# Bonus sums in eight matmuls, W_o's products and split placed elsewhere, a front with earlier constants and its shift on GpSimd

**Profile.** How to read it: one execution, slowest core, us unless ns; L and a number is a source line. 1 busy time by engine, 2 the same in 40 slices (tenths; PEclk the granted TensorE clock), 3 DMA queues, 4 the chain that set the end, 5 groups by cost and what they waited for, 6 DMA issues and landing times. The chain is left out here.

```text
span 3227.6 us, 61454 instructions
## 1 busy us (share of the span) xinstructions
PE 3011.4 (93%) x22368; PEld 2350.4 (73%) x22368; DVE 1892.7 (59%) x2578; ACT 1240.5 (38%) x2109; POOL 966.1 (30%) x685
## 2 busy tenths in 40 slices
PE   5886899999999999989999769999999999889999
PEld 2231688888888888868888657777777778678887
DVE  6994654564445655565455267777777777433332
ACT  4775222232222322222222166666666666322221
POOL 1100434433333344433333122332323323022121
PEclk9997899999999999999999879999999999999999
DMA  7554634363335433353332333444444444322221
GB/s 221 187 192 158 191 120 125 123 180 121 123 122 155 147 117 123 125 152 123 122 122 84 108 119 112 131 129 133 123 135 121 138 132 127 122 95 84 85 91 65
DMA packets 332951, 418.17 MB, mean 130 GB/s; under 512 B 33761, under 2 KB 199137, under 8 KB 332737
## 3 DMA queue, kind: packets, MB, share of 16 engines
q1 hardware_dynamic: 332736, 415.04, 40.8%
HBM read 270.77 MB, written 142.61 MB: 128 GB/s over the span
## 5 line engine op out<-in xcount | busy, mean ns | idle before, releaser
L733 POOL TENSOR_TENSOR p_xx<-p_h 128x512 f32<-128x512 f32 x256 | 393.9, 1539 | 944.8 <-DVE p_prod L797 854.4
L918 PE MATMUL p_out<-p_hi,p_whi 128*128 128x512 f32 x1536 | 602.3, 392 | 15.2 <-DVE p_lo L789 12.2
L918 PE MATMUL p_out<-p_lo,p_whi 128*128 128x512 f32 x1536 | 603.0, 393 | 0.0
L918 PE MATMUL p_out<-p_hi,p_wlo 128*128 128x512 f32 x1536 | 602.0, 392 | 0.0
L797 DVE SCALAR_TENSOR_TENSOR p_prod<-p_mix,p_maa,p_xx 128x512 f32<-128x512 f32 x256 | 192.0, 750 | 633.9 <-issue 473.1
L868 ACT ACTIVATE p_stage<-p_out 128x512 f32<-128x512 f32 x256 | 153.2, 598 | 817.7 <-PE p_out L918 817.7
L1361 ACT COPY r_rbd<-r_rb 64x512 f32<-64x512 f32 x448 | 282.6, 631 | 318.5 <-DVE r_rb L1220 300.1
L1173 POOL TENSOR_TENSOR r_kb<-r_kb,r_decays 128x512 f32<-128x512 f32 x192 | 228.9, 1192 | 565.0 <-PE r_a L1530 471.3
L789 DVE TENSOR_TENSOR p_lo<-p_xf,p_hi 128x512 fp32r<-128x512 f32 x256 | 367.0, 1442 | 0.1
L918 PEld LDWEIGHTS p_out<-p_hi,p_whi 128*128 128x128 f32 x1536 | 290.1, 189 | 79.8 <-DVE p_lo L789 13.3
L918 PEld LDWEIGHTS p_out<-p_hi,p_wlo 128*128 128x128 f32 x1536 | 290.1, 189 | 64.0
(11 more groups left out here) (135 smaller groups left out, 4976.0 us busy)
## 6 DMA issues: line engine op xcount, KB each, us to landing
p_h<-hT SPq DMA_DIRECT2D x256, 256.5 KB, 2.9
p_factor<-in_factors SPq DMA_DIRECT2D x128, 256.0 KB, 2.9
n_x<-in_hidden SPq DMA_DIRECT2D x32, 512.0 KB, 6.4
hT<-n_h SPq DMA_DIRECT2D x64, 256.0 KB, 2.5
wT<-n_stage SPq DMA_DIRECT2D x64, 256.0 KB, 2.0
kT<-p_stage SPq DMA_DIRECT2D x64, 256.0 KB, 2.1
rT<-p_stage SPq DMA_DIRECT2D x64, 256.0 KB, 2.1
gT<-p_stage SPq DMA_DIRECT2D x64, 256.0 KB, 2.1
```

The source lines that it names most:

```text
L733: pool.tensor_tensor(xx[:, b % 2, :], h[:, b, 0:WIN], h[:, b, 1:WIN + 1], ALU.subtract).then_inc(xx_ready.sem, 1)
L918: mm = pe.matmul(ps_out[n % 4][:], left, right, start=b == 0 and xs is hi and ws is w_hi, stop=b == CB - 1 and xs is lo)
```

**Starting point.**

| what | before |
|---|---|
| time, median of 3 | 3231.55 us |
| profiled execution, its own time | 3229.41 us |
| its span | 3227.6 us |
| mean granted clock of TensorE | 0.973 |
| PE busy | 3011.4 us (93%) |
| DVE busy | 1892.7 us (59%) |
| ACT busy | 1240.5 us (38%) |
| POOL busy | 966.1 us (30%) |

**Computes.**

```python
x = x + attn(layernorm(x)); x = x + ffn(layernorm(x))
# attn, h = layernorm(x):
xx = shifted - h                                  # the token before, minus this token
z = tanh((h + xx * maa_x) @ w1)                   # 5 groups of 32
mix = einsum('btfd,fdc->fbtc', z, w2)
xw, xk, xv, xr, xg = (h + xx * (maa_i + mix_i))
r, k, v = xr @ W_r.T, xk @ W_k.T, xv @ W_v.T;  g = silu(xg @ W_g.T)
w = exp(-exp(tanh(xw @ dw1) @ dw2 + time_decay))
# by head and token t, S is 64x64:
out_t = r_t @ (u[:, None] * outer(k_t, v_t) + S)  # the bonus: sum over n of r*u*k, times v_t
S = outer(k_t, v_t) + w_t[:, None] * S
y = group_norm(out) * gamma + beta;  attn = (y * g) @ W_o.T
# ffn:
sum over 8 factors of (x @ factor) / sqrt(8) + bias
```

**Modification.** In the front, the constants count on two semaphores: four early loads (`vectors`), which the first slots wait for, and six later ones (`consts`), which TensorE waits for ahead of its first mix and VectorE ahead of w2's split, now in slot 9. The shift xx = h[t-1] - h[t] moves from VectorE to GpSimd, ahead of the carry. A window's statistics start one slot later. In the recurrence, the bonus sums come out with tokens on the partitions: eight matmuls with r*k as weights (128x128) and two columns of bonus each, in place of eight with 32 columns of bonus as weights and one turn of the result; ScalarE copies them once in place of three copies. The 24 W_o products of the second half lie behind levels 0, 3 and 4 in place of 0 to 4. W_o's pieces are loaded a chunk earlier, and each is split behind a level (2, 4, 5) in place of at the chunk's end.

```diff
@@ -146,7 +146,7 @@
             sem(n) for n in ("d_done", "td_ready", "out_done", "rated", "copied"))
         passed = sem("passed")
         block = ctx.enter_context(nc.Block())
-        N_CONSTS = 16 * 10
+        N_VECTORS, N_CONSTS = 16 * 4, 16 * 6
 
         def of(n):
 
@@ -158,7 +158,7 @@
 
         def norm_from(w):
 
-            return 0 if w == 1 else (w - 1) * CB - 2
+            return 0 if w == 1 else (w - 1) * CB - 1
 
         def after(eng, semaphore, count):
 
@@ -179,8 +179,8 @@
             load_x(0)
             with nc.allow_non_contiguous_dma(reason="vectors of channels"):
                 for tile, src in ((maa, maa_x), (maaw, maa_w), (bias, bias_dram)):
-                    sp.dma_start(tile[:], columns(src)).then_inc(consts, 16)
-            sp.dma_start(w1s[:], w1.rearrange("(b p) d -> p b d", p=P)).then_inc(consts, 16)
+                    sp.dma_start(tile[:], columns(src)).then_inc(vectors, 16)
+            sp.dma_start(w1s[:], w1.rearrange("(b p) d -> p b d", p=P)).then_inc(vectors, 16)
             load_x(1)
             for part in range(3):
                 sp.dma_start(w2_full[part * DMIX:(part + 1) * DMIX, :], w2_dram).then_inc(consts, 16)
@@ -243,9 +243,16 @@
         def _(pool):
             pool.wait_ge(zeroed, 3)
 
-            for n in range(NB - CB):
+            for n in range(NB):
                 w, b = of(n)
                 pool.wait_ge(h_ready, n + 1)
+                after(pool, carried, n - CB + 1)
+
+                after(pool, xf_ready, n - 2 * CB + 1)
+                pool.tensor_tensor(xx[:, w % 2, b, :], h[:, w % 2, b, 0:WIN], h[:, w % 2, b, 1:WIN + 1],
+                                   ALU.subtract).then_inc(xx_ready, 1)
+                if n >= NB - CB:
+                    continue
 
                 after(pool, xxx_ready, n - CB + 1)
                 pool.tensor_copy(h[:, 1 - w % 2, b, 0:1], h[:, w % 2, b, WIN:WIN + 1]).then_inc(carried, 1)
@@ -286,11 +293,6 @@
             def shifted(n):
                 w, b = of(n)
                 dve.wait_ge(h_ready, n + 1)
-                after(dve, carried, n - CB + 1)
-
-                after(dve, xf_ready, n - 2 * CB + 1)
-                dve.tensor_tensor(xx[:, w % 2, b, :], h[:, w % 2, b, 0:WIN], h[:, w % 2, b, 1:WIN + 1],
-                                  ALU.subtract).then_inc(xx_ready, 1)
                 dve.wait_ge(xx_ready, n + 1)
 
                 after(dve, z_done, n - 3)
@@ -322,15 +324,19 @@
                 statistics(0, j)
             aggregate(0)
             scales(0)
-            dve.wait_ge(consts, N_CONSTS)
-
-            dve.tensor_copy(w2[:], w2_full[:]).then_inc(w2_ready, 1)
-            dve.wait_ge(w2_ready, 1)
-            dve.tensor_tensor(w2[2 * DMIX:, :], w2_full[2 * DMIX:, :], w2[2 * DMIX:, :].bitcast(F32),
-                              ALU.subtract).then_inc(w2_ready, 1)
+            dve.wait_ge(vectors, N_VECTORS)
+
+            def split_w2():
+                dve.wait_ge(consts, N_CONSTS)
+                dve.tensor_copy(w2[:], w2_full[:]).then_inc(w2_ready, 1)
+                dve.wait_ge(w2_ready, 1)
+                dve.tensor_tensor(w2[2 * DMIX:, :], w2_full[2 * DMIX:, :], w2[2 * DMIX:, :].bitcast(F32),
+                                  ALU.subtract).then_inc(w2_ready, 1)
 
             for n in range(SLOTS):
                 w, b = of(n)
+                if n == CB + 1:
+                    split_w2()
                 if has(n - MIX_LAG - 1):
                     mix(n - MIX_LAG - 1)
                 if b == Z_LAG and 0 < w <= NW:
@@ -404,7 +410,7 @@
             root(0)
             for j in range(SUB):
                 normalise(0, j)
-            act.wait_ge(consts, N_CONSTS)
+            act.wait_ge(vectors, N_VECTORS)
 
             for n in range(SLOTS):
                 w, b = of(n)
@@ -454,6 +460,7 @@
                 w, b = of(n)
                 if n == 0:
                     pe.wait_ge(w2_ready, 2)
+                    pe.wait_ge(consts, N_CONSTS)
                 if b == 0:
                     pe.wait_ge(zw_loaded[w % 2], 16 * 3 * (w // 2 + 1))
                 after(pe, prod_ready, n - 1)
@@ -953,18 +960,17 @@
         sig, sem = phase.counter, phase.semaphore
         HALF = CHUNK // 2
         GB = CB // 2
-        QUAD = 32
         LOW = 6
+        SPLITS = (2, 4, 5)
 
         ident = sb("ident", [P, P])
         masks = sb("masks", [P, LOW + 2, HALF // 2], I32)
-        bonus = sb("bonus", [P, CB, QUAD])
+        bonus = sb("bonus", [P, CB, 2])
         gam, bet = sb("gam", [P, CB]), sb("bet", [P, CB])
         rb, kb, wb, vb, rbd, decays, at = shared
         gb = sb("gb", [P, CB, CHUNK])
         near = sb("near", [P, H, HALF])
         rk = sb("rk", [P, CB, CHUNK])
-        turned = sb("turned", [P, CHUNK])
         dsb = sb("dsb", [P, H])
         kt = sb("kt", [P, C])
         state = sb("state", [P, 2, CB, HEAD])
@@ -1022,7 +1028,7 @@
         kt_copied = sig("kt_copied", 2)
 
         k_done = sig("k_done", LEVELS)
-        N_CONSTS = 16 * 8
+        N_CONSTS = 16 * 6
         N_ZEROED = 5
         block = ctx.enter_context(nc.Block())
 
@@ -1069,6 +1075,10 @@
 
             return range(3 * i, min(3 * i + 3, CB)) if isinstance(i, int) and 3 * i < CB else ()
 
+        def piece_at(i, l):
+
+            return tuple(weight_pieces(i))[SPLITS.index(l):SPLITS.index(l) + 1] if l in SPLITS else ()
+
         def next_pieces(i, ahead=0):
 
             n = 3 * (i + ahead - NCH - 1) if isinstance(i, int) else -1
@@ -1096,9 +1106,7 @@
                 with nc.allow_non_contiguous_dma(reason="vectors of channels"):
                     u = faaaa.rearrange("(b j) n -> j n b", j=2)
                     for j in range(2):
-                        for half in range(2):
-                            sp.dma_start(bonus[HEAD * j:HEAD * (j + 1), GB * half:GB * half + GB, 2 * half + j],
-                                         u[j][:, GB * half:GB * half + GB]).then_inc(consts, 16)
+                        sp.dma_start(bonus[HEAD * j:HEAD * (j + 1), :, j], u[j]).then_inc(consts, 16)
                     sp.dma_start(ident[:], ident_dram).then_inc(consts, 16)
                     sp.dma_start(gam[:], columns(gamma)).then_inc(consts, 16)
                     sp.dma_start(bet[:], columns(beta)).then_inc(consts, 16)
@@ -1123,6 +1131,7 @@
             load_r(0, 0, 0)
             load_consts()
             load_v(0, 0, 0)
+            split_load(sp, weight_pieces(0))
 
             def body(i, pair, parity):
                 if has(i, 2):
@@ -1142,7 +1151,7 @@
                     load_r(i, parity, 1)
                     sp.wait_ge(s_done.sem, s_done.now(i - 1))
                     load_v(i, parity, 1)
-                split_load(sp, weight_pieces(i))
+                split_load(sp, weight_pieces(i + 1) if isinstance(i, int) else ())
                 if has(i, 4):
                     sp.wait_ge(x1_done.sem, x1_done.now(i - 4))
                     sp.dma_start(x1_dram[bass.ds((i - 4) * CHUNK, CHUNK), :], xb[:, parity]
@@ -1334,7 +1343,7 @@
                         products(i, pair, parity, 1)
                     if l == 6 and has(i, 2):
                         gate(i)
-                split_low(dve, weight_pieces(i))
+                    split_low(dve, piece_at(i, l))
                 next_low(dve, next_pieces(i))
 
             steps(dve, body)
@@ -1368,19 +1377,9 @@
 
             def copy_sums(i):
 
-                act.wait_ge(d_done.sem, d_done.now(i, 0))
-                act.wait_ge(d_done.sem, d_done.now(i - 1))
-                act.copy(turned[:], bank_of(SUMS)[:, :CHUNK]).then_inc(d_copied.sem, 1)
-
-            def copy_turned(i):
-
                 act.wait_ge(d_done.sem, d_done.now(i))
                 act.wait_ge(diag_done.sem, diag_done.now(i - 1))
-                src = bank_of(SUMS)[:, CHUNK:CHUNK + P].rearrange("p (j r) -> p j r", j=GB)
-                for half in range(2):
-                    copied = act.copy(dsb[:, H // 2 * half:H // 2 * half + H // 2].rearrange("p (j m) -> p j m", m=2),
-                                      src[:, :, 2 * half:2 * half + 2])
-                copied.then_inc(d_copied.sem, 1)
+                act.copy(dsb[:], bank_of(SUMS)[:, :H]).then_inc(d_copied.sem, 1)
 
             def spread_near(i, parity):
 
@@ -1449,18 +1448,20 @@
                     y_high(i, parity)
                 if has(i):
                     place_r(i, parity, 2)
-                    copy_turned(i)
                     place_r(i, parity, 3)
+                    split_high(act, piece_at(i, 2))
                     place_r(i, parity, 4)
                 if has(i, 1):
                     squares(i)
                 if has(i):
                     place_r(i, parity, 5)
+                    split_high(act, piece_at(i, 4))
                 if has(i, 2):
                     scale_norm(i, 0)
                     scale_norm(i, 1)
                 if has(i):
                     place_r(i, parity, 6)
+                    split_high(act, piece_at(i, 5))
```

(27 more changed lines are left out.)

**Estimate beforehand.** The prediction took VectorE to bound the front and TensorE the recurrence from level 2 on. Constants 10, shift 10, W_o's places 13 and split 8 summed to 41 us saved, giving 3191 us, range 3163 to 3224.

**Effect.** Change in run time: +0.74%.

The changed kernel took 3255.22 us (median of five runs, 3253.74 to 3257.46) against 3231.55 us for the kernel before beside it (3225.59 to 3237.58): a ratio of 1.0074, 95% interval 1.0059 to 1.009. It is slower by 24 us, outside the predicted range.

The account below looks back on a forecast made before the run.

Parts of the forecast that it names:

- The step that failed first: Recurrence, bonus sums: eight sums of full weight loads without a turn cost the same as eight narrow ones; 0 us.
- The step that failed second: Recurrence: TensorE runs without real waits from level 2 on, so its own time counts; basis of the 13 us.
- The estimate for the products themselves: Recurrence, W_o products between outputs and next level: two interruptions of 0.2 us each saved in 32 chunks, 13 us.
- That the two engines hold each other up: Front: VectorE and GpSimd seem to slow each other, one reason to credit the shift only 10 of 40 us.
- Loading the constants that the first slots need apart from the others: Front: VectorE waits 14.3 us before the first block for constants mostly needed later; loading apart gives back about 10 us.
- The shift on GpSimd: Front: moving the shift frees about 40 us of VectorE, of which only 10 us were credited.
- The split of W_o between levels: Recurrence: W_o's split stops VectorE 7.0 us between chunks, three times; spread between levels, about 8 us of 20 back.
- The rival that the prediction named, 3263 us: Front and recurrence: GpSimd holds VectorE up and TensorE's clock drops, outweighing 18 us of gains; slower 0.10.
- Its larger half: Front: GpSimd holds VectorE up by about 1.1 us a block where 0.6 is saved, 30 us over 64 blocks.
- Its other half: Recurrence: narrow sums or the new order drop TensorE's clock in every chunk, another 0.6 us in 32.

**Why the prediction was wrong.**

The main cause of the slower time is the new form of the bonus sums in the recurrence. With the old sums put back alone the kernel took 3192.8 us, 62.4 us less than the changed one (3255.2) and 1.2% less than before. About 24 us of that is the sums' own length on TensorE: so much they cost with the old places of W_o's products. The other 38 come from what they do together with the new places, in which no product with W_o lies behind levels 1 and 2 any more. Chunk lengths below are those of the second chunk of the loop's body, which has no pauses that the profile leaves unexplained; they are called undisturbed.

- **The step that failed first: eight sums with full weights, and no turn of them, were taken as even with eight narrow ones and the turn.** They are not. The old sums took 0.65 us and the turn 0.33; the new ones take 1.95 us in every chunk, on an engine that was busy 578.7 of the 600 us from 2100 to 2700 in the kernel before. Undisturbed chunks grew by 1.0 us from it (27.5 to 28.5 with W_o's places as before), and the kernel by 24.4 us (3208.33 to 3232.76). The time goes by the columns of weights: with 64 columns of weights in place of 128 the sums took 1.05 us, with 32 moving columns in place of 2 they took 1.97. The two moving columns that made the products look small saved nothing. The Trainium skill, "TensorE: Matmul & The Clock Gate", section "LDWEIGHTS (loading the stationary operand)", gives the time of a load: about the number of columns over 1.2, in ns, whatever the rows. For 16 loads of 128 columns that is 1.7 us, an estimate from that page; the trace has 1.95 for the 16 loads with their matmuls. The profile before held the price as well: the turned keys, eight loads of 128x128, took 1.09 us there, so sixteen (two for each float32 product) would be about 2 us.
- **The step that failed second: "TensorE runs without real waits from level 2 on, so its own time counts".** That was true with the products in place: with the new sums and the old places VectorE's scaling of r started 0.73 us ahead of GpSimd's scaling of k, and level 3 did not wait. The estimate for the products themselves was good: with the old sums, taking them out of levels 1 and 2 shortened undisturbed chunks from 27.5 to about 26.95 us and the kernel by 15.5 us (13 were predicted). But with the new sums the turn no longer stood between level 1 and the outputs either, level 2 came earlier against VectorE's work, and GpSimd's scaling of k, which follows level 2, started 0.07 us ahead of VectorE's scaling of r. The latter then took 1.62 us in place of 0.68, and level 3 waited 1.08 us for its result. In the kernel with old sums the order was the other way round by 0.19 us, and nothing waited. Moving one other VectorE instruction behind that scaling, with everything else as changed, took the wait away: 28.0 us in place of 29.2 for a chunk, 3233.5 us in place of 3255.2. For such a chunk the parts close: 27.5 before, plus 1.0 for the sums, less 0.5 for the places, is 28.0; the wait makes it 29.1 of the 29.2. For the kernel they close less well: the move gave back 21.7 of the 38 us, and no run settles the other 16. The granted clock fell in seven chunks of that kernel and in three with the old sums, about 17 and 6 us by the lengths of the chunks, an estimate, which would be most of it.
- **That the two engines hold each other up was seen, but in the wrong place.** The prediction feared it for the front, where VectorE would be held up by the shift on GpSimd. There the rows show little of it (the product after the shift took 797 ns in the mean, 752 before); in the recurrence it decided the time. The row of 1.57 us at 1853.58 that the prediction quoted from the kernel before shows the same collision, with GpSimd's scaling started 0.04 us ahead of it and ended 0.54 us before it:

```profile
1853.54 1.07 POOL L1173 TENSOR_TENSOR r_kb<-r_kb,r_decays 128x512 f32<-128x512 f32 x1 [2.12 <-PE r_a L1530]
```

  The engine that starts second is stretched, and which one that is depended here on 0.07 us one way and 0.19 us the other. The Trainium skill, "SBUF — State Buffer", section "SBUF: two separate sides", states it as a lock on a shared pair of ports that the first to start holds for its whole instruction, against VectorE operations with two inputs in SBUF. The trace nearly agrees: GpSimd's 1.15 us from 2468.64 ended at 2469.79, and VectorE's scaling, started at 2468.71, ended 0.54 us after that, at 2470.33, a little less than the 0.68 us that it takes undisturbed.
- **Loading the constants that the first slots need apart from the others: right.** 10 us were credited; the front's first low-rank product came 8.4 us earlier.
- **The shift on GpSimd: 10 us were credited and none came.** The last low-rank product came 8.4 us earlier (256.5 to 248.1), just as the first. So the rest of the front, with 43.9 us of work taken from VectorE, the statistics a slot later and w2's split in slot 9, took as long as before. The shift on GpSimd takes 1154 ns in place of 685, and VectorE stood idle 53.2 us in all until it was done. That fits slots bound by the way of one block through the engines and no longer by VectorE's work, but no run took the shift apart from the rest of the front.
- **The split of W_o between levels: right in kind, too low.** 8 us were predicted; in the kernel with sums and places as before, the first six chunks took 162.2 us in place of 176.9, 14.7 us. The stops of 7 us between chunks gave way to waits of about 1.7 us and pieces of 1.2. The mean granted clock in these chunks rose from 0.78 to 0.84, so part of the gain may be the clock's.
- **The rival that the prediction named, 3263 us, held in part.** Its larger half, 30 us lost in the front because GpSimd holds VectorE up, did not come; that its figure lies near the measured one is luck. Its other half was a lower clock in every chunk from the narrow sums or the new order, about 19 us. The granted clock did fall more often, the first time after a pause of 1.35 us ahead of level 0 and during the sums, as these stretches show (busy us of each engine, then PEclk, DMA share and GB/s):

```profile
2056.00:2087.00 31.00, 28.51 (x419) 24.12 (x418) 22.95 (x35) 18.63 (x35) 8.52 (x7) 1.00 0.41 124
...
2116.00:2150.00 34.00, 31.55 (x419) 26.71 (x418) 22.81 (x35) 18.45 (x35) 8.50 (x7) 0.90 0.38 113
```

  Both stretches are the first chunk of the loop's body in the changed kernel. At full clock it takes 30.7 us, with 6.8 us at the half level (1.2 GHz in place of 2.4) it takes 33.8. Six such falls between 2100 and 2700 us, against one before, cost about 13 us by the lengths of these chunks, an estimate, within the total and not beside it. All of them lie in the first chunk of the loop's body. In the one profile of each kernel, with sums and places both put back there was none, with either put back alone three, so each seems to bring some; with 32 moving columns in the sums there were still six, so it isn't the two columns. Why the clock falls in some turns of the loop and not in others was not isolated.

Without the new sums the forecast would have been near: 3191 us was predicted, and the kernel with all of the change but the sums took 3192.8. That is partly luck, since errors of its parts cancel: 24.4 us came from front and split together (28 predicted), where the shift brought 10 less and the split nearly 7 more than credited, and 15.5 from the places (13 predicted).

**What to carry to other kernels.**

Price a small matmul by the columns of its stationary side as well as of its moving side, and take the price from a row with the same weights: here eight loads of 128x128 for turned keys, 1.09 us, said what the sixteen of the sums would cost, about 2. Before work is taken out of a gap on the bounding engine, follow the other engines' chain across the gap to the next instruction that needs it, and write down the margin; 0.1 us of margin between VectorE and GpSimd is none, and the order of their first starts is worth arranging by hand. When several edits act on one loop, test them apart and together: here W_o's new places were good by 15.5 us with the old sums and bad by 22.5 with the new ones.

**What the runs showed of the hardware that was not expected.**

A scaling on VectorE took 0.68 us when it started 0.19 us before GpSimd's scaling, which then took 1.51 us in place of 1.15, and 1.62 us when it started 0.07 us after it. The copy of the bonus onto the diagonal, one line of 1.31 us on VectorE, decided by its place ahead of that scaling or behind it whether a chunk took 29.2 or 28.0 us, with everything else as changed. Sums with 64 columns of weights in place of 128 took 1.05 us in place of 1.95. Sums with 2 and with 32 moving columns took 1.95 and 1.97 us with the same weights.
